# Second attention in row strips of TensorE, with full products that nobody reads beside them

## The diff under test

The score products of the second attention use only the strip of rows in which a unit's operands stand: 25 rows for the transposed scores (24 and the row of the maxima), 24 for the others. `qop` no longer has blocks of zeros, so it is a quarter as large and its clearing goes away; the maxima go to the row behind each unit's 24. The two kinds of product alternate, and the one of tile v takes unit u ^ 2, so that neighbours stand in different strips. The maxima are stored in the order that this gives. Two sorts of products whose results nobody reads are added: a block of 18 with 128 rows and 512 columns, once, in the first tile's step at its unit 4, and one such product ahead of every second unit in each step in which both tiles exist. The buffer of the experts that lay in `qop` gets a tensor of its own.

```diff
@@ -29,7 +29,7 @@
 QUADS = UNITS // 4
 QROWS = 3 * D1
 UROWS = 32
-MROW = P - 1
+KROWS = QROWS + 1
 HALF = UNITS // 2
 
 GT = 4
@@ -223,13 +223,12 @@
 
     def add_slot(self, sb):
         n = len(self.q)
-        self.q.append(sb(f"qop{n}", [P, QUADS, 4, D], F32R))
+        self.q.append(sb(f"qop{n}", [P, QUADS, D], F32R))
         self.k.append(sb(f"kop{n}", [P, QUADS, D], F32R))
 
     def clear(self, pool, slot):
 
-        pool.memset(raw(self.k[slot][:]), 1.0)
-        pool.memset(raw(self.q[slot][:]), 0.0).then_inc(self.cleared, 1)
+        pool.memset(raw(self.k[slot][:]), 1.0).then_inc(self.cleared, 1)
...
@@ -243,7 +242,7 @@
         quads = slice(2 * h, 2 * h + 2)
         rows = d["qop"][t.slot].rearrange("(g v) r n -> v r g n", g=QUADS)
         for v in range(4):
-            dst = self.q[t.slot][v * UROWS:v * UROWS + QROWS, quads, v]
+            dst = self.q[t.slot][v * UROWS:v * UROWS + QROWS, quads]
             sp.dma_start(raw(dst), rows[v, :, quads]).then_inc(self.loaded[h][t.slot], 16)
@@ -998,6 +997,7 @@
 
         block = ctx.enter_context(nc.Block())
         LAG = 3
+        FILL = 18
         FIRST = Step(0, 0, 1)
 
@@ -1031,6 +1031,10 @@
             rows = wdb[DUP:P]
             halves = [(lo[:, c], we_raw[:, 1, c], hi[:, c]) for c in range(DC)]
             return [halves[0], (at(rows, n.rnd), wed_raw[DUP:P, 1], at(rows, n.rnd)), halves[1]]
+
+        def opposite(u):
+
+            return u ^ 2
 
@@ -1060,7 +1064,7 @@
                 if not t.inside(TILES):
                     return
                 after(sp, neg_t_ready, t, 2, h + 1)
-                sp.dma_start(raw(qop[t.slot][MROW:P, 2 * h:2 * h + 2]), neg_t[:, h]).then_inc(max_loaded[h][t.slot], 16)
+                sp.dma_start(raw(qop[t.slot][QROWS:P:UROWS, 2 * h:2 * h + 2]), neg_t[:, h]).then_inc(max_loaded[h][t.slot], 16)
 
@@ -1255,8 +1259,21 @@
                     if m == 1:
                         mm.then_inc(sel_done, 1)
 
+                def keep_active(count):
+
+                    for c in range(count):
+                        pe.matmul(pv_ps[:], lhsT=kop[0][:, c % QUADS, 0:P], rhs=kop[0][:, 0:2].rearrange("p g n -> p (g n)"),
+                                  start=True, stop=True)
+
+                def spare(u):
+
+                    pe.matmul(s_ps[j % 2][:, 1], lhsT=kop[v.slot][:, u // 4, 0:P],
+                              rhs=kop[v.slot][:, u // 8 * 2:u // 8 * 2 + 2].rearrange("p g n -> p (g n)"), start=True, stop=True)
+
                 for u in range(UNITS):
                     j, k = divmod(u, 2)
+                    if t.known and t.n == 0 and u == 4:
+                        keep_active(FILL)
                     if t.inside(TILES):
 
...
                             after(pe, prob_ready, t.plus(-1), UNITS, UNITS - 1 + u)
-                        for c in range(DC):
-                            mm = pe.matmul(st_ps[u % 2][:, c * D:(c + 1) * D], lhsT=kop[t.slot][:, u // 4, c * P:(c + 1) * P],
-                                           rhs=qop[t.slot][:, u // 4, u % 4], start=True, stop=True)
-                        mm.then_inc(st_done, 1)
                     if v.inside(TILES):
 
                         if u % HALF == 0:
@@ -1277,11 +1290,22 @@
                             after(pe, smax_ready, v, PAIRS, j - 1)
                         elif k == 0:
                             after(pe, smax_ready, v.plus(-1), PAIRS, PAIRS - 1 + j)
-                        for q in range(2):
-                            mm = pe.matmul(s_ps[j % 2][:, k, q * D:(q + 1) * D], lhsT=qop[v.slot][0:MROW, u // 4, u % 4, q * P:(q + 1) * P],
-                                           rhs=kop[v.slot][0:MROW, u // 4], start=True, stop=True)
-                        if k == 1:
-                            mm.then_inc(s_done, 1)
+                    if v.inside(TILES) and t.inside(TILES) and u % 2:
+                        spare(u)
+                    for c in range(DC):
+                        if t.inside(TILES):
+                            strip = slice(u % 4 * UROWS, u % 4 * UROWS + KROWS)
+                            st = pe.matmul(st_ps[u % 2][:, c * D:(c + 1) * D], lhsT=kop[t.slot][strip, u // 4, c * P:(c + 1) * P],
+                                           rhs=qop[t.slot][strip, u // 4], start=True, stop=True, tile_position=(u % 4 * UROWS, 0))
+                        if v.inside(TILES):
+                            w = opposite(u)
+                            strip = slice(w % 4 * UROWS, w % 4 * UROWS + QROWS)
+                            sm = pe.matmul(s_ps[j % 2][:, k, c * D:(c + 1) * D], lhsT=qop[v.slot][strip, w // 4, c * P:(c + 1) * P],
+                                           rhs=kop[v.slot][strip, w // 4], start=True, stop=True, tile_position=(w % 4 * UROWS, 0))
+                    if t.inside(TILES):
+                        st.then_inc(st_done, 1)
+                    if v.inside(TILES) and k == 1:
+                        sm.then_inc(s_done, 1)
                     if u == 2:
...
 
                     if not w_.inside(TILES):
                         return
-                    src = smax[:, w_.slot, 8 * h:8 * h + 8].rearrange("p u q -> p q u")
+                    src = smax[:, w_.slot, 8 * h:8 * h + 8].rearrange("p (g v) q -> p q v g", g=2)
                     after(dve, smax_ready, w_, PAIRS, 4 * h + 4)
                     after(dve, neg_done, w_.plus(-1), 2, h + 1)
-                    dve.tensor_scalar(neg[:, h], src, -1.0, None, ALU.mult).then_inc(neg_ready, 1)
+                    dve.tensor_scalar(neg[:, h].rearrange("p q (v g) -> p q v g", g=2), src, -1.0, None, ALU.mult).then_inc(neg_ready, 1)
 
@@ -1344,7 +1368,7 @@
                         negated(v, 0)
                     if v.inside(TILES):
                         after(dve, s_done, v, PAIRS, j + 1)
-                        dve.tensor_reduce(smax[:, v.slot, 2 * j:2 * j + 2].rearrange("p u q -> p (u q)"),
+                        dve.tensor_reduce(smax[:, v.slot, opposite(2 * j):opposite(2 * j) + 2].rearrange("p u q -> p (u q)"),
                                           s_ps[j % 2][:].rearrange("p u (q n) -> p (u q) n", q=2), AX_X, ALU.max).then_inc(smax_ready, 1)
                     if j in (5, 6) and o.inside(TILES):
@@ -1758,7 +1782,7 @@
         h = sb("e_h", [P, 2, 2, 2 * P], F32)
         ht = pair("e_ht", [P, 2, 2, 2 * P])
         y = sb("e_y", [P, 2, 2, D], F32)
-        back = [raw(keep["operands"].q[0][:]).rearrange("p g v n -> p (g v) n"), sb("e_back", [P, TILES, D], F32)[:]]
+        back = [sb(f"e_back{k}", [P, TILES, D], F32) for k in range(TOP)]
 
         h_clear, back_mix = sem("e_h_clear"), sem("e_back_mix")
         xs_loaded = [sem(f"e_xs_loaded{i}") for i in range(XS)]
```

## What the kernel has to compute

```python
def _L1_xattn_ref(q, k, v, gamma):
    B, Dq, Lq = q.shape                       # 32, 64, 256
    Dv, Lk = (v.shape[-2], v.shape[-1])       # 64, 256
    h = N_HEAD                                # 8
    dq = Dq // h
    dv = Dv // h
    qh = q.reshape(B, h, dq, Lq)
    kh = k.reshape(B, h, dq, Lk)
    vh = v.reshape(B, h, dv, Lk)
    scale = 1.0 / jnp.sqrt(jnp.asarray(dq, dtype=q.dtype))
    qk = jnp.einsum('bhdq,bhdl->bhql', qh, kh) * scale
    sm = jax.nn.softmax(qk, axis=-1)
    ret = jnp.einsum('bhql,bhdl->bhdq', sm, vh)
    return gamma * ret.reshape(B, Dv, Lq)
...
x = x + jnp.tanh(g_xattn[0]) * _L0_xattn_ref(_layernorm(x), ctx_2048, ctx_2048, ...)
x = x + jnp.tanh(g_ffn[0]) * _L0_ffn_ref(_layernorm(x), ...)
x = x + jnp.tanh(g_xattn[1]) * _L1_xattn_ref(_layernorm(x), ctx_2048, ctx_2048, L1_xattn_gamma)
x = x + jnp.tanh(g_ffn[1]) * _L1_ffn_ref(_layernorm(x), ...)
```

## Where the time went without the edit

| what | value |
|---|---|
| time, median of 3 runs (lowest to highest) | 782.56 us (781.45 to 783.92) |
| profiled execution: its own time | 784.48 us |
| profiled execution: span of the trace | 782.7 us |
| PE busy, share of the span | 641.2 us, 82% |
| DVE busy | 498.9 us, 64% |
| ACT busy | 421.2 us, 54% |
| POOL busy | 286.1 us, 37% |
| score products for the maxima, first and last start | 260.1 and 507.3 us |
| mean granted clock of PE from 250 to 270 us, in shares of full speed | 0.67 |
| mean granted clock of PE from 270 to 290 us | 0.96 |
| mean granted clock of PE from 290 to 510 us | 1.00 |

### Profiler output for the unedited kernel

The page is one execution under the profiler, slowest core; times in us unless marked ns, Lnnn a source line. Parts: engine busy times, 40 slices in busy tenths (PEclk is TensorE's granted clock), DMA queues, the critical chain, the costliest instruction groups (busy, mean ns, idle before and its releaser), DMA issues. The chain is left out here.

```text
span 782.7 us, 16203 instructions
## 1 busy us (share of the span) xinstructions
PE 641.2 (82%) x4878; PEld 501.9 (64%) x4878; DVE 498.9 (64%) x858; ACT 421.2 (54%) x852; POOL 286.1 (37%) x383
## 2 busy tenths in 40 slices
PE   4788879999997699999999999977985269999200
PEld 3677657898886566666666666636874159999200
DVE  4878767788878767887788877843671124444133
ACT  3888843443445387778778777773630104555100
POOL 3455561322245734333444344222037400000375
PEclk9999969999998799999999999996997569999755
DMA  5444472000002433333333334100012222433254
GB/s 147 119 112 134 121 255 88 1 1 0 0 21 56 141 110 100 111 109 98 93 113 104 101 91 119 44 3 0 1 41 102 72 68 82 125 121 107 77 158 128
DMA packets 67998, 68.02 MB, mean 87 GB/s; under 512 B 10356, under 2 KB 64212, under 8 KB 67956
## 3 DMA queue, kind: packets, MB, share of 16 engines
q1 hardware_dynamic: 62724, 53.19, 22.9%
q0 software_dynamic: 5232, 14.29, 5.9%
HBM read 37.43 MB, written 29.75 MB: 86 GB/s over the span
## 5 line engine op out<-in xcount | busy, mean ns | idle before, releaser
L1347 DVE TENSOR_REDUCE a_smax<-a_s 128x4 f32<-128x1024 f32 x128 | 154.5, 1209 | 47.6 <-PE a_s L1281 47.4
L1181 ACT ACTIVATE a_prob<-a_st 128x512 f32<-128x512 f32 x256 | 144.6, 591 | 34.9 <-PE a_st L1269 33.8
L1269 PE MATMUL a_st<-qop,kop 128*128 128x256 f32 x512 | 120.7, 318 | 1.0 <-ACT a_prob L1181 0.9
L1269 PEld LDWEIGHTS a_st<-qop,kop 128*128 128x128 f32 x512 | 77.2, 189 | 60.3 <-ACT a_prob L1181 44.7
L1281 PE MATMUL a_s<-kop,qop 127*128 127x256 f32 x512 | 104.7, 290 | 5.5 <-DVE a_smax L1347 3.3
L1281 PEld LDWEIGHTS a_s<-kop,qop 127*128 127x128 f32 x512 | 80.8, 196 | 7.1 <-DVE a_smax L1347 4.0
L1238 PE MATMUL a_pv<-a_prob,a_vt 128*32 128x256 f32 x1024 | 81.6, 391 | 0.7 <-ACT a_pv_sb L1166 0.7
L805 POOL TENSOR_TENSOR f_hs_lo<-f_kept,f_hs_hi 128x512 fp32r<-128x512 f32 x32 | 41.3, 1320 | 85.8 <-ACT f_hs_hi L755 85.8
L1908 POOL DMA_INDIRECT qop<-expert_rows,r_slot x16 | 16.0, 1001 | 103.4 <-issue 103.4
L122 PE MATMUL f_bank<-f_xt_hi,w_hi 128*128 128x512 f32 x128 | 51.6, 403 | 1.2 <-DVE w_raw L847 0.6
L123 PE MATMUL f_bank<-f_xt_lo,w_hi 128*128 128x512 f32 x128 | 50.9, 398 | 0.0
(11 more groups left out here) (253 smaller groups left out, 1651.4 us busy)
## 6 DMA issues: line engine op xcount, KB each, us to landing
kop<-kop_rows SPq DMA_DIRECT2D x128, 48.0 KB
qop<-qop_rows SPq DMA_DIRECT2D x128, 48.0 KB
sorted_rows<-x_all SPq DMA_DIRECT2D x1, 5120.0 KB, 17.4
e_xs<-sorted_rows SPq DMA_DIRECT2D x40, 128.0 KB, 2.2
expert_rows<-e_y SPq DMA_DIRECT2D x40, 128.0 KB, 1.8
kop_rows<-k_hi SPq DMA_DIRECT2D x32, 128.0 KB, 2.3
qop_rows<-q_hi POOLq DMA_DIRECT2D x30, 128.0 KB, 2.5
x_all<-in_x SPq DMA_DIRECT2D x4, 512.0 KB, 5.2
```

Source lines behind the costliest of these rows:

```text
L1181: act.activation(prob[:, u % 8], st_ps[u % 2][:], ACT.Exp, scale=SCALE1).then_inc(prob_ready, 1)
L1269: mm = pe.matmul(st_ps[u % 2][:, c * D:(c + 1) * D], lhsT=kop[t.slot][:, u // 4, c * P:(c + 1) * P], rhs=qop[t.slot][:, u // 4, u % 4], st ...
L1347: dve.tensor_reduce(smax[:, v.slot, 2 * j:2 * j + 2].rearrange("p u q -> p (u q)"), s_ps[j % 2][:].rearrange("p u (q n) -> p (u q) n", q=2 ...
```

## Forecast, written ahead of the run

The prediction took TensorE as the bound. Tiles gave about -19 us over 15 tiles, the block of 18 +6 and an earlier second tile -3: sum -16, about 766 us; it predicted 764 us, range 744 to 800.

## Timing with the edit

Slower: a run takes 2.7% more time than it did.

The changed kernel takes 803.84 us (median of 10 runs, 797.33 to 804.97) against 782.34 us for the kernel before, run beside it: ratio 1.0268, 95% interval 1.0242 to 1.0293, so it is slower by 21.5 us. The profiled execution has a span of 803.4 us.

What follows compares the result with a forecast made beforehand.

Steps and rivals of the forecast that it cites:

- TensorE bounds the stage: Steady stretch of the second attention: TensorE busy for all of 20.00 us, VectorE and ScalarE for 15.5 and 15.6.
- The two score products of a unit run side by side in their strips, so eight products take 0.48 us, and 0.19 us for the ends beside the value products stays: Score products of two units: 0.48 us for the eight instead of 0.96, with the 0.19 at the sides kept.
- The unread product costs 0.24 us and about 0.1 us for the changes around it: Single 512-column product per two units: 0.24 us; switching may cost 0.1 us each time, about half of that taken.
- The block of 18 costs 6 us: Unread products once in the path: 4.3 us at 0.24 each, more while the clock is low, estimated 6 us.
- The second tile starts up to 3 us earlier without the clearing of the large query tile: Start of the second tile: dropping that clearing lets it begin a little earlier, perhaps 3 us.
- With cheap switches nearer 748 us: Whole kernel: if changes between strips and full products are cheap, nearer 748 us than about 766.
- The clock falls and the kernel ends near 830 us: Strips use a quarter of the rows; at half pace part of the time, near 830 us; chance of slower 0.29.

## Afterwards

### Why the prediction was wrong

The forecast was a gain of 18 us, to 764 us, with a range of 744 to 800 us; the kernel became 21.5 us slower and took 803.84 us.

The main cause is the unread product ahead of every second unit. Without it, and with everything else of the change kept, the kernel took 754.38 us and a tile 13.30 us at a granted clock of 1.00; with it 803.84 us and 16.64 us at the same clock. It costs 3.3 us a tile, more than the 2.5 us that the strips gain over the 15.83 us of the kernel before. The block of 18 unread products adds its 6.7 us once.

Below, a stretch means products of one sort that stand together on TensorE: strips, full rows, or the value products' columns.

- *TensorE bounds the stage*: right. It was busy for 20.00 of 20 us before and after, at a granted clock of 1.00.
- *The two score products of a unit run side by side in their strips, so eight products take 0.48 us, and 0.19 us for the ends beside the value products stays*: the first half was right. The products of the two tiles start at the same time. Without the single unread products the eight took 0.45 us in one stretch where nothing was waited for, and 0.62 us where the second unit waited for an exponential; with each unread product moved one unit earlier they took 0.44 us. But in the changed kernel the unread product stands between the two units, so there are two stretches of 0.43 us, 0.86 us together instead of 0.67.
- *The unread product costs 0.24 us and about 0.1 us for the changes around it*: this is the step that failed, with the one before it. The product alone is right: added to the kernel before, between products of full rows, it took 0.23 us. Between strips it took 0.43 us, and it parted the strips as well. The ends of stretches were the term that was too small. The forecast kept 0.19 us for one stretch of score products in two units and added about 0.1 us for the unread product. The changed kernel has three such stretches in two units, two of strips and the unread product, and each has ends of about 0.2 us, 0.6 us together.
- Together the forecast for two units was about 1.57 us, 0.15 less than the 1.72 us before; measured were 0.43 + 0.43 + 0.43 + 0.57 = 1.86 us, 0.14 more. Over the eight pairs of a tile the forecast was 1.1 to 1.4 us less; it became 0.81 us more (a little less than 8 times 0.14, as in some pairs a transpose stands beside the unread product and shares its ends).
- *The block of 18 costs 6 us*: it took 6.7 us, about as forecast; together with slower units around it, most of the loss ahead of it at the lower clock, the first tile grew by 8.6 us.
- *The second tile starts up to 3 us earlier without the clearing of the large query tile*: it didn't. The first transposed scores started at 272.21 us before and at 272.67 us after.
- *With cheap switches nearer 748 us*: the forecast's own terms do not give this. A gain of 1.9 us a tile over 15 tiles, 6 us for the block and 3 us for the earlier start come to about 757 us from 782.
- *The clock falls and the kernel ends near 830 us*: not in the changed kernel, which kept 1.00. It was no idle fear: without the block of 18 the clock stayed at 0.50 and the kernel took 978.99 us.

What a stretch costs beyond its products can be read from the weight loads (PEld) in the changed kernel's timeline, one unit's strips and the load of the value products behind them:

```profile
399.95 0.18 PEld L1298 LDWEIGHTS a_st<-qop,kop 25*128 25x128 f32 x1 [0.24 <-issue]
...
400.06 0.18 PEld L1298 LDWEIGHTS a_st<-qop,kop 25*128 25x128 f32 x1
...
400.17 0.28 PE L1298 MATMUL a_st<-qop,kop 25*128 25x256 f32 x1
...
400.38 0.16 PEld L1242 LDWEIGHTS a_pv<-a_prob,a_vt 128*32 128x32 f32 x8
```

The second load comes 0.11 us behind the first, the second product 0.11 us behind that, and the next sort can load only 0.21 us later. By an estimate from these rows, two paces of 0.11 us would do for the unit's products, side by side; the stretch lasts 0.43 us, so about 0.2 us are its ends. The Trainium skill, TensorEngine Tiling (Array Packing), Key Properties, says that changing the tiling mode, and not just the tile, drains the engine; the runs agree, with 0.43 us for a product between strips that takes 0.23 us among its own sort. That the order alone matters was shown by moving the unread product one unit earlier: the same products took 792.47 us instead of 803.84. How the 0.2 us divide between the end of the old products and the loading of the new weights was not measured by itself.

What stays open: whether the single unread products help to keep the granted clock up, or could simply be left out. Without them three of four executions took about 754 us, 27 us less than the kernel before, and the profiled one held 1.00 in the steady stretch; the fourth took 866.17 us at a mean clock of 0.727. No trace shows where its clock fell, and four executions do not tell how often it would.

### What to carry to other kernels

Count the changes between full rows, row strips and column strips on TensorE, not only the products: here a stretch of two strips, or of one unread product, cost about 0.2 us besides 0.22 or 0.23 us for its products. One product of another sort in the middle of a stretch of strips cost 0.43 us for itself and 0.24 to 0.41 us by parting them, against 0.23 us for its own work. Over a whole tile it was less, since other products part half of the pairs anyway and ScalarE is close behind: taking all eight out won 3.3 us, 0.42 us each. A product that is added for the clock's sake belongs beside products of its own sort, and whether it is needed at all is worth measuring first, in enough executions to see whether the clock holds. When a stage is bound by one engine, another engine close behind (ScalarE, here busy for 18.67 of 20 us once the unread products were gone) takes back part of what a cheaper order gives.

### What the runs showed of the hardware that was not expected

Being busy did not by itself bring the clock up. With two strips at a time, the single unread products and no block of 18, TensorE was busy without a gap from 310 to 690 us, and the granted clock stayed at 0.50 throughout. With the block, 18 products of full rows in 6.7 us, it was at 1.00 from 290 us to the end of the stage, and so it was in the profiled execution without the single unread products. This does not hold for every order of strips: with four strips at a time the clock fell to 0.50 soon after the block and later rose to 1.00 again with no further block, as from 312 to 320 us.

Four strips really run side by side: eight products of 256 columns took 0.44 to 0.45 us with the ends of the stretch, where products of full rows take 0.96 us without them (0.24 us for two back to back). The Trainium skill, TensorE: Matmul & The Clock Gate, Part 3, says that products in different row groups run concurrently; the trace agrees, with starts within 0.02 us.
